# Attention output stored turned and unscaled, with value matmuls issued in pairs and a fourth probability buffer

## Chip, cores and metric

One core of a Trainium2 chip (trn2). The metric is the device time of one execution in microseconds. Before the change it is 1394.89 us, the median of three runs (1394.78 to 1396.25).

## What is computed

Two layers on x of shape (4, 1024, 256), f32. The part that matters here is the first layer's attention and where its result is used:

```python
xn = _layernorm(x)
q, k, v = xn @ Wq, xn @ Wk, xn @ Wv            # 16 heads of 16
a = softmax(where(causal, q k^T / 4, -inf))
s = einsum('blhe,hed->bld', a @ v, Wout)
g = silu(moe(xn))                              # 8 experts, top 2, limited capacity
x = x + s * g
# second layer: linear recurrence, and a gated network with quantised weights
```

The capacity is int(1.25 * 4096 / 8) = 640 rows per expert.

## The kernel before

The program has four stages, each a block of its own with its semaphores: build_project, build_attend, build_experts and build_finish. Every engine walks its own hand-written list, and semaphores (primed at 16) order them.

**Attention.** There are 16 units (4 batch rows x 4 quads of 4 heads). A unit has NS = 12 steps (qc, j): four key tiles for the first half of the queries and eight for the second. Masked steps are narrower (512, 384, 256, 128 columns). For each step and head PE writes a transposed score tile scoreT (L918) into one of NTURNED = 3 PSUM banks; ScalarE takes the exponential into probs (L964); on masked steps POOL cuts the causal triangle (L839). LAG = 2 steps later `values` (L890 to L902) multiplies probs with the values of four heads, in f32, into outps, where row 16 of each head's 17 (VW = DH + 1) holds the sum of weights. In the same slots PE also writes the plain scores of a unit one or two ahead (row_tile, L865 to L874) into one of NSCORE = 3 banks. From these VectorE takes the row maxima (L989 with the causal mask, L993 without), four tiles per slot. At the end of those tiles VectorE splits the maxima in six small steps (split_max), PE turns them (turn_max, L876), ScalarE copies them (L948) and SP writes them into qst (max_rows, L773). A slot s on PE is: for h in 0 to 3, scoreT(s, h), one row_tile, and at h == 2 the value block of step s - 2:

```python
for h in range(4):                               # L914
    scoreT matmul, waits exp_done of three tiles before
    row_tile, waits max_done of three tiles before
    if h == 2 and s >= LAG: values(u, q, s - LAG)
```

At s = 6 and 2 ScalarE copies outps to outT (COPY_OUT, L958), at 7 and 3 PE turns it in four transposes into small (turn_out, L883 to L888), at 8 and 4 VectorE takes the reciprocal of the sums and multiplies (normalise, L1022 to L1031), and SP stores the heads as rows of attn_rows (L791). The weights of expert 0 are split into high and low parts beside the last batch row (PIECE_AT: ScalarE L973, POOL L846).

**Experts.** For each of eight experts: gate and up products, hidden, down, each a product of split f32 parts (split_product, L104 to L109). Between the gates and the down blocks the next expert's queue is turned and split (turn_queue L1219, VectorE split_queue L1343).

**Closing stage.** Its head (`first` of each engine) projects the attention rows with Wout in eight chunks of 512 tokens. For a chunk n, SP loads attn (L1522, two buffers, free when turned), PE turns it with 8 transposes (turn_attn, L1599), ScalarE takes the high part (attn_hi, L1693), VectorE the low part (attn_lo, L1778), PE multiplies by Wout (project, L1616), ScalarE keeps the result (L1700). POOL meanwhile issues the gathers of chunks 0 and 1, eight indirect DMAs each (gather, L1559), then waits for VectorE's variance and does the power step and side of front (L1573). VectorE's list is attn_lo(0), attn_lo(1), mix(0), attn_lo(2) to (4), add_first(0), attn_lo(5), variance(0), attn_lo(6), root(0) and scale_rows(0), attn_lo(7), mix(1). When all eight are kept, PE turns xn of chunk 0 (turn_xn, L1621) and the bodies begin.

## Time and profile before

| | us |
|---|---|
| profiled execution, its own time | 1390.35 |
| its span, first to last instruction | 1388.6 |
| median of three runs | 1394.89 |
| PE busy in the span | 1249.5 (90%) |
| VectorE (DVE) busy | 1006.1 (72%) |
| ScalarE (ACT) busy | 701.1 (50%) |
| GpSimd (POOL) busy | 338.7 (24%) |

PE is the matmul engine, PEld its weight loads. Matmuls are pipelined, so their recorded durations overlap: the distance from start to start is what one costs. The same is true of ScalarE's and VectorE's, to a lesser degree. PEclk is the clock granted to PE as a share of 2.4 GHz. "idle before <- X" names what released the engine.

### The profile page before, as it was taken

The page shows a single profiled execution, that of the slowest core. Times are in us where ns is not written, and L with a number is a line of the kernel's source. Part 1 is how long each engine was busy: PE and PEld are TensorE (multiplying, and loading weights), DVE is VectorE, ACT ScalarE, POOL GpSimd, SP SyncE. Part 2 cuts the span into 40 slices and gives each one's busy share as a digit, 9 for nine tenths or more (in the row PEclk, how much of TensorE's full clock was granted, in tenths as well). Part 3 has the DMA queues.
Part 4 walks back from the last instruction along what each step waited for, and adds up shares of the span by engine and source line. Part 5 has one row for each costly group of instructions (what it writes and reads, how often), then busy time and mean ns, then how long its engine had stood idle before and what let it go on. Part 6 is the DMA issues. An engine that isn't in the chain of part 4 may idle for free. (4 is left out here: it accounts for less than half of the span.)

```text
span 1388.6 us, 23173 instructions
## 1 busy us (share of the span) xinstructions
PE 1249.5 (90%) x8203; PEld 885.3 (64%) x8203; DVE 1006.1 (72%) x2607; ACT 701.1 (50%) x1462; POOL 338.7 (24%) x378
## 2 busy tenths in 40 slices
PE   6777547999999999999789999999978789999997
PEld 6666412333333333333289999999967778888887
DVE  7799967999999999988045564555633478888873
ACT  3355302777777777787644454455523433333332
POOL 1066471112111122277400000000030444444110
PEclk9999855999999999999989999999989899999999
DMA  8067798354566446621133123331220712222100
GB/s 299 2 154 177 162 157 166 51 79 63 75 85 87 67 63 84 84 66 52 56 141 129 50 92 118 130 129 39 103 99 32 219 31 62 69 69 70 37 16 31
DMA packets 119443, 128.28 MB, mean 92 GB/s; under 512 B 45140, under 2 KB 96022, under 8 KB 119328
## 3 DMA queue, kind: packets, MB, share of 16 engines
q1 hardware_dynamic: 112704, 112.37, 35.6%
q0 software_dynamic: 6144, 13.65, 3.6%
q10 hardware_dynamic: 480, 0.79, 0.4%
q8 instruction: 65, 1.06, 0.3%
q14 instruction: 50, 0.41, 0.1%
HBM read 85.08 MB, written 44.43 MB: 93 GB/s over the span
## 5 line engine op out<-in xcount | busy, mean ns | idle before, releaser
L964 ACT ACTIVATE probs<-scoreT 128x512 f32<-128x512 f32 (+3 forms) x768 | 329.1, 496 | 127.4 <-PE scoreT L918 122.0
L873 PE MATMUL score<-kst,qst 96*128 96x512 bf16 (+3 forms) x768 | 253.1, 345 | 28.8 <-DMA vst<-v_rows 22.7
L989 DVE CUSTOM_DVE_ANT_0 score<-score,queue 128x512 f32<-128x512 f32 (+3 forms) x512 | 245.4, 506 | 42.1 <-PE score L873 36.4
L918 PE MATMUL scoreT<-qst,kst 99*128 99x512 bf16 (+3 forms) x768 | 240.6, 333 | 10.1 <-issue 6.0
L918 PEld LDWEIGHTS scoreT<-qst,kst 99*128 99x128 bf16 x768 | 74.7, 99 | 189.8 <-ACT probs L964 135.1
L993 DVE TENSOR_REDUCE rowmax<-score 128x1 f32<-128x512 f32 x256 | 175.6, 686 | 6.8 <-PE score L873 6.7
L899 PE MATMUL outps<-probs,vst 128*17 128x512 f32 (+3 forms) x1536 | 161.9, 493 | 2.4 <-POOL probs L839 1.7
L839 POOL TENSOR_SCALAR_AFFINE_SELECT probs<-probs 128x512 f32<-128x512 f32 x128 | 81.9, 640 | 330.7 <-ACT probs L964 330.6
L873 PEld LDWEIGHTS score<-kst,qst 96*128 96x128 bf16 x768 | 76.1, 99 | 92.0 <-DMA vst<-v_rows 23.1
L1300 ACT CAST hhi<-hidden 128x320 fp32r<-128x320 f32 x128 | 59.0, 461 | 125.4 <-DVE hidden L1355 125.4
L1359 DVE TENSOR_TENSOR hlo<-hidden,hhi 128x320 fp32r<-128x320 f32 x128 | 65.1, 509 | 77.8 <-ACT hhi L1300 77.8
L1355 DVE TENSOR_TENSOR hidden<-act_out,ups 128x320 f32<-128x320 f32 x128 | 62.3, 487 | 62.7 <-ACT act_out L1296 40.3
L1206 POOL TENSOR_SCALAR fresh<-fresh 128x1536 f32<-128x1536 int32 x2 | 8.2, 4096 | 327.6 <-DMA fresh<-in_L_attn_Wout 327.6
L1725 ACT CAST fhhi<-fhidden 128x512 fp32r<-128x512 f32 x48 | 29.8, 621 | 86.3 <-DVE fhidden L1857 86.3
L989 DVE DVE_READ_ACCUMULATOR2_ANT rowmax<- 128x1 f32 x512 | 72.7, 142 | 0.0
L107 PE MATMUL yps<-split,fhhi 128*128 128x256 f32 x224 | 65.0, 290 | 6.8 <-DVE fhlo L1780 4.6
L1569 POOL DMA_INDIRECT answer<-answers,index x64 | 63.4, 991 | 23.5 <-issue 17.1
L819 POOL DMA_INDIRECT queues<-xn_all,slots x64 | 63.1, 986 | 15.5 <-issue 14.1
L899 PEld LDWEIGHTS outps<-probs,vst 128*17 128x17 f32 x1536 | 25.8, 95 | 62.8 <-ACT probs L964 45.8
L108 PE MATMUL yps<-split,fhlo 128*128 128x256 f32 x224 | 64.3, 287 | 0.0
L109 PE MATMUL yps<-split,fhhi 128*128 128x256 f32 x224 | 64.2, 287 | 0.0
L1296 ACT ACTIVATE act_out<-gps 128x320 f32<-128x320 f32 x128 | 55.5, 433 | 5.4 <-PE gps L109 5.4
(287 smaller groups left out, 3226.8 us busy)
## 6 DMA issues: line engine op xcount, KB each, us to landing
qk_parts<-parts SPq DMA_DIRECT2D x32, 384.0 KB, 2.7
qst<-qk_parts SPq DMA_DIRECT2D x96, 128.0 KB, 7.4
kst<-qk_parts SPq DMA_DIRECT2D x90, 128.0 KB, 7.9
fresh<-in_L_ffn_wg SPq DMA_DIRECT2D x8, 1024.0 KB, 7.1
fresh<-in_L_ffn_wu SPq DMA_DIRECT2D x8, 1024.0 KB, 9.1
raw<-in_L_ffn_wd SPq DMA_DIRECT2D x8, 1024.0 KB, 11.3
queues<-zeros SPq DMA_DIRECT2D x10, 512.0 KB, 7.1
queue<-queues SPq DMA_DIRECT2D x8, 640.0 KB, 5.1
```

The source lines that it names most:

```text
L107: nc.tensor.matmul(out, left[0], right[0], start=first, stop=False)
L108: nc.tensor.matmul(out, left[1], right[0], start=False, stop=False)
L109: return nc.tensor.matmul(out, left[0], right[1], start=False, stop=last)
L839: nc.gpsimd.affine_select(out=tile, in_=tile, compare_op=ALU.is_ge, fill=0.0, base=0, pattern=[[0, 4], [1, P]], channel_multiplier=-1).the ...
L873: nc.tensor.matmul(bank[:, 0:width], qst[q][0:STACK, h, qt * P:(qt + 1) * P], kst[q][0:STACK, h, k0:k0 + width], start=True, stop=True).th ...
L899: mm = nc.tensor.matmul(outps[32 * h:32 * h + VW, off:BANK], vst[q][:, j, h * VW:(h + 1) * VW], probs[s % 3][:, h, off:BANK], start=j == 0 ...
L918: nc.tensor.matmul(scoreT[m % NTURNED][:, off:BANK], kst[q][:, h, j * P:(j + 1) * P], qst[q][:, h, qc * BANK + off:(qc + 1) * BANK], start ...
L964: nc.scalar.activation(probs[s % 3][:, h, off:BANK], scoreT[m % NTURNED][:, off:BANK], ACT.Exp).then_inc(exp_done, 1)
L989: nc.vector.tensor_tensor_reduce(out=bank, in0=bank, in1=causal[:, BANK - width:BANK], scale=1.0, scalar=-3e38, op0=ALU.add, op1=ALU.max, ...
L993: nc.vector.tensor_reduce(top, bank, AX.X, ALU.max).then_inc(max_done, 1)
L1359: nc.vector.tensor_tensor(hlo[:, f, cols], hidden[n % 2][:, :], hhi[:, f, cols].bitcast(F32), ALU.subtract).then_inc(hlo_done, 1)
L1569: nc.gpsimd.indirect_dma_start(answer[k][s][:, t, :], None, g.answers, bass.IndirectOffsetOnAxis(ap=index[s][:, k, t:t + 1], axis=0)).then ...
```

## The change

Attention: values are issued in pairs. At h == 2 of an odd slot s come the value blocks of steps s - 3 and s - 2, at even slots none. probs has four buffers. turn_out and normalise go, the store runs one slot earlier and writes outT as it is, head by head, to attn_t (16 x 512) and the sums to weight_sums (1 x 512): 8 DMAs where 1 stood. TAIL goes from 5 to 4, which shifts the slots of the splitting pieces by one. Experts: the sums of weights are loaded as 128 x 512, turned into reciprocals by VectorE behind the gates of expert 0, and stored to shares. Closing stage: attn is loaded already turned (256 x 512), with the shares broadcast over the 16 rows of each head in two more DMAs. POOL multiplies them (scale_attn); turn_attn goes. The split weights of matrix 2 get a tile of their own (late), and queue lives to the end of the program.

```diff
+NPROBS = 4
-TURN_OUT = {TPC + LAG + 1: 0, LAG + 1: 1}
-NORMALISE = {TPC + LAG + 2: 0, LAG + 2: 1}
+KEEP_OUT = {TPC + LAG + 1: 0, LAG + 1: 1}
-TAIL = LAG + 3
+TAIL = LAG + 2
...
-                    if s in NORMALISE:
+                    if s in KEEP_OUT:
...
-                            sp.wait_ge(heads_step, PRIME + ((i * QUADS + done) * 2 + qc + 1) * 2)
+                            sp.wait_ge(out_copied, PRIME + (i * QUADS + done) * 2 + qc + 1)
...
+                            for h in range(4):
+                                head = 4 * q + h
+                                sp.dma_start(g.attn_t[head * DH:(head + 1) * DH, tokens],
+                                             outT[qc][32 * h:32 * h + DH, :]).then_inc(out_kept[qc], 16)
+                                sp.dma_start(g.weight_sums[head:head + 1, tokens],
+                                             outT[qc][32 * h + DH:32 * h + VW, :]).then_inc(out_kept[qc], 16)
...
-                    pe.wait_ge(heads_step, PRIME + (2 * u - 1) * 2)
+                    pe.wait_ge(max_copied, PRIME + u)
...
-                        if h == 2 and s >= LAG and exists(i, unit):
-                            values(u, q, s - LAG)
-                        if h == 2 and s < LAG and exists(i, unit - 1):
-                            values(u - 1, (unit - 1) % QUADS, NS + s - LAG)
+                        if h == 2 and s % 2 == 1:
+                            for past in (s - LAG - 1, s - LAG):
+                                if past >= 0 and exists(i, unit):
+                                    values(u, q, past)
+                                if past < 0 and exists(i, unit - 1):
+                                    values(u - 1, (unit - 1) % QUADS, NS + past)
...
+                        act.wait_ge(out_kept[half], PRIME + KEPT * (u - half))
                         nc.scalar.copy(outT[half][:, :], outps[:, :]).then_inc(out_copied, 1)
                     if exists(i, unit):
-                        act.wait_ge(pv_done, PRIME + u * NS + s - 2)
+                        act.wait_ge(pv_done, PRIME + u * NS + s - NPROBS + 1)
...
...
@@ experts, VectorE @@
+                    if e == 0:
+                        dve.wait_ge(sums_in, PRIME + 16)
+                        nc.vector.reciprocal(sums[:, :], sums[:, :]).then_inc(sums_turned, 1)
                     if more:
                         split_queue(e + 1, 0)
...
@@ closing stage, SP @@
-                    sp.wait_ge(attn_turned, PRIME + n - 1)
...
+                    sp.wait_ge(alo_done, PRIME + n - 1)
+                    sp.dma_start(attn[s][:, :, :], g.attn_t[:, rows_of(n)].rearrange("(c p) t -> p c t", p=P)).then_inc(attn_in[s], 16)
+                    for c in range(KC):
+                        heads = g.shares[c * P // DH:(c + 1) * P // DH, rows_of(n)]
+                        sp.dma_start(shares[s][:, c, :], heads.unsqueeze(1).broadcast_to([P // DH, DH, CHUNK])).then_inc(attn_in[s], 16)
...
@@ closing stage, POOL @@
+                def scale_attn(n, s, i):
+                    pool.wait_ge(attn_in[s], PRIME + 16 * (1 + KC) * (i + 1))
+                    nc.gpsimd.tensor_tensor(attn[s][:, :, :], attn[s][:, :, :], shares[s][:, :, :], ALU.mult).then_inc(attn_scaled, 1)
+
                 def first():
+                    scale_attn(0, 0, 0)
                     gather(0, 0, 0)
+                    scale_attn(1, 1, 0)
+                    scale_attn(2, 0, 1)
                     nc.gpsimd.memset(rstd_power[:, :], -0.5).then_inc(power_set, 1)
                     pool.wait_ge(power_set, PRIME + 1)
+                    scale_attn(3, 1, 1)
                     gather(1, 1, 0)
+                    for n in range(B, 2 * B):
+                        scale_attn(n, n % 2, n // 2)
...
@@ closing stage, PE @@
-                    turn_attn(0, 0, 0)
-                    for i in range(0, B - 1):
-                        for s in range(2):
-                            turn_attn(i * 2 + s + 1, 1 - s, turn(s, i))
-                            project(i * 2 + s, s)
-                    turn_attn(2 * B - 1, 1, B - 1)
-                    for s in range(2):
-                        project(2 * B - 2 + s, s)
+                    for n in range(2 * B):
+                        project(n, n % 2)
```

ScalarE's attn_hi and VectorE's attn_lo read attn in SBUF where they read the transposes in PSUM.

## Rows read from the trace of the kernel before

**Rows 1.** Windows by stage; columns: us, busy us of each engine, PEclk, DMA, GB/s.

```profile
230.80:697.70 466.90, 448.74 (x3152) 159.03 (x3152) 391.31 (x1327) 344.61 (x823) 135.31 (x180) 0.99 0.46 71
...
1072.00:1127.20 55.20, 39.43 (x277) 37.51 (x278) 24.88 (x47) 20.15 (x21) 27.10 (x30) 0.85 0.54 160
```

**Rows 2.** Windows of one steady unit, cut after every second value block.

```profile
435.16:439.89 4.73, 4.51 (x36) 1.48 (x32) 4.32 (x16) 3.07 (x10) 1.27 (x2) 1.00 0.77 117
439.89:444.38 4.49, 4.49 (x40) 1.95 (x36) 4.41 (x17) 3.37 (x8) 0.64 (x1) 1.00 1.07 119
444.38:449.72 5.34, 5.34 (x36) 1.65 (x32) 4.75 (x14) 5.06 (x11) 0.00 (x0) 1.00 1.09 122
449.72:455.43 5.71, 5.71 (x41) 2.02 (x37) 5.21 (x22) 4.15 (x9) 0.64 (x1) 1.00 0.31 72
455.43:459.67 4.24, 4.22 (x36) 1.52 (x32) 3.85 (x15) 2.30 (x8) 1.27 (x2) 1.00 0.04 8
459.67:463.66 3.99, 3.99 (x36) 1.54 (x32) 3.77 (x12) 3.31 (x8) 1.27 (x2) 1.00 0.00 0
```

**Rows 3.** Timeline of PE in that unit: start, us, what [idle before].

```profile
445.77 0.38 PE L873 MATMUL score<-kst,qst 96*128 96x512 bf16 x1
446.08 1.05 PE L899 MATMUL outps<-probs,vst 128*17 128x512 f32 x8
447.07 0.39 PE L918 MATMUL scoreT<-qst,kst 99*128 99x512 bf16 x1
...
450.03 0.60 PE L887 MATMUL small<-ident,outT 128*128 128x128 f32 x4
450.47 0.38 PE L918 MATMUL scoreT<-qst,kst 99*128 99x512 bf16 x1
```

**Rows 4.** Timeline of ScalarE there.

```profile
442.86 2.56 ACT L964 ACTIVATE probs<-scoreT 128x512 f32<-128x512 f32 x5 [0.28 <-PE scoreT L918]
445.32 0.58 ACT L958 COPY outT<-outps 128x512 f32<-128x512 f32 x1
```

**Rows 5.** Timeline of VectorE there.

```profile
445.47 0.69 DVE L993 TENSOR_REDUCE rowmax<-score 128x1 f32<-128x512 f32 x1
446.07 0.42 DVE L989 CUSTOM_DVE_ANT_0 score<-score,queue 128x256 f32<-128x256 f32 x1
...
446.41 0.68 DVE L993 TENSOR_REDUCE rowmax<-score 128x1 f32<-128x512 f32 x1
```

**Rows 6.** Groups by line, VectorE: busy us, mean ns, idle before.

```profile
L1026 DVE RECIPROCAL recip<-small 128x16 f32<-128x16 f32 x32 | 8.1, 255 | 32.9 <-PE small L887 32.9
```

**Rows 7.** Timeline of the end of attention.

```profile
692.40 0.36 SPq L791 DMA_DIRECT2D attn_rows<-heads  x1
```

**Rows 8.** Timeline of POOL in the head of the closing stage.

```profile
1075.70 0.19 POOL L1564 COPY index<-slots 128x8 uint32<-128x8 uint32 x1 [46.12 <-issue]
...
1086.56 0.13 POOL L1589 MEMSET rstd_power<- 128x4 f32 x1
...
1110.95 1.06 POOL L1575 TENSOR_TENSOR power<-fvar,rstd_power 128x4 f32<-128x4 f32 x1 [13.21 <-DVE fvar L1808]
1114.30 2.42 POOL L1578 TENSOR_TENSOR side<-fxn,dmat 128x1024 f32<-128x1024 f32 x1 [2.29 <-DVE fxn L1827]
```

**Rows 9.** DMA issues: KB each, median us to landing.

```profile
state<-attn_rows SPq DMA_DIRECT2D x8, 512.0 KB, 4.7
```

**Rows 10.** Timeline of VectorE, ScalarE and PE there.

```profile
1090.29 1.30 DVE L1770 TENSOR_SCALAR answer<-answer,share 128x256 f32<-128x256 f32 x4 [4.07 <-DMA answer<-answers,index]
...
1091.45 1.02 ACT L1696 CAST fhhi<-ftps 128x1024 fp32r<-128x1024 f32 x1
...
1093.60 1.22 DVE L1780 TENSOR_TENSOR fhlo<-ftps,fhhi 128x1024 fp32r<-128x1024 f32 x1
...
1115.27 1.47 DVE L1766 COPY share<-weights 128x8 f32<-128x8 f32 x1
...
1119.59 1.10 PE L1626 MATMUL ftps<-ident,fxn 128*128 128x128 f32 x8 [1.10 <-ACT projected L1700]
```

More of the change, by code:

```diff
@@ L75, in parts @@
     def parts(g, m):
-        return g.split[:, m, :], g.split[:, MATS + m, :]
+        return (g.split[:, m, :], g.split[:, 2 + m, :]) if m < 2 else (g.late[:, 0, :], g.late[:, 1, :])
 def build_constants(nc, ctx, g):
@@ L699, in build_attend @@
         vst = [sb(f"vst{q}", [P, QT, 4 * VW], F32) for q in range(QUADS)]
-        probs = [sb(f"probs{n}", [P, 4, BANK], F32) for n in range(3)]
+        probs = [sb(f"probs{n}", [P, 4, BANK], F32) for n in range(NPROBS)]
         rowmax = [sb(f"rowmax{n}", [P, 2, 4, QT], F32) for n in range(2)]
@@ L705, in build_attend @@
         outT = [sb(f"outT{n}", [P, BANK], F32) for n in range(2)]
-        recip = sb("recip", [P, TPC, 4], F32)
-        heads = [sb(f"heads{n}", [P, TPC, 4 * DH], F32) for n in range(2)]
         score = [psum(f"score{n}", [P, BANK]) for n in range(NSCORE)]
@@ L737, in build_attend @@
         out_copied = sem("out_copied")
-        out_turned = sem("out_turned")
-        heads_step = sem("heads_step")
-        heads_out = [sem(f"heads_out{n}") for n in range(2)]
+        out_kept = [sem(f"out_kept{n}") for n in range(2)]
         LOADS = 2 * len(TERMS) + 1
         MAXSTEPS = 6
+        KEPT = 16 * 2 * 4
         def slots(eng, slot):
@@ L881, in turn_max @@
                                         g.identb[:, :]).then_inc(max_turned, 1)
-                def turn_out(u, qc):
-                    pe.wait_ge(out_copied, PRIME + 2 * u + qc + 1)
-                    pe.wait_ge(heads_step, PRIME + (2 * u + qc) * 2)
-                    for t in range(TPC):
-                        mm = nc.tensor.transpose(small[:, t, :], outT[qc][:, t * P:(t + 1) * P], g.ident[:, :])
-                    mm.then_inc(out_turned, 1)
                 def values(u, q, s):
@@ L963, in slot @@
                             act.wait_ge(scoreT_done, PRIME + u * 4 * NS + m + 1)
-                            nc.scalar.activation(probs[s % 3][:, h, off:BANK], scoreT[m % NTURNED][:, off:BANK],
+                            nc.scalar.activation(probs[s % NPROBS][:, h, off:BANK], scoreT[m % NTURNED][:, off:BANK],
                                                  ACT.Exp).then_inc(exp_done, 1)
@@ L1036, in slot @@
                     ahead, tiles = tiles_beside(s)
-                    if s in NORMALISE and exists(i, unit - NORMALISE[s]):
-                        normalise(u - NORMALISE[s], NORMALISE[s])
                     split = {FIRST_TILES - 1: [[], [], [], [0]], FIRST_TILES: [[1], [2], [3, 4, 5], []]}.get(s)
@@ L1124, in build_experts @@
         next_lo = sem("next_lo")
+        sums_in = sem("sums_in")
+        sums_turned = sem("sums_turned")
+        sums_out = sem("sums_out")
         weights = (wg, wu, wd)
@@ L1172, in body @@
                         load_weights(e + 1)
-                    else:
+                    if e == 0:
+                        sp.wait_ge(sums_turned, PRIME + 1)
+                        sp.dma_start(g.shares.rearrange("h (a t) -> (h a) t", a=P // H), sums[:, :]).then_inc(sums_out, 16)
+                    if not more:
                         load_next()
@@ L1444, in build_finish @@
         gps, ups = [[bank[:, n, :] for n in range(2)] for bank in (gate_bank, up_bank)]
-        attn = [state[s][:, :, :].rearrange("p c (a d) -> p (c a) d", d=D) for s in range(2)]
+        attn = state
+        shares = [g.queue[:, 0:TPC, :].rearrange("p a d -> p (a d)").rearrange("p (c t) -> p c t", c=KC), sb("shares1", [P, KC, CHUNK])]
         ahi, alo = [[part[:, s * KC:(s + 1) * KC, :] for s in range(2)] for part in (hhi, hlo)]
-        attn_ps = [tps, gate_bank]
         proj_ps = [yps, up_bank[:, :, :].rearrange("p b (a d) -> p (b a) d", d=D)]
@@ L1779, in attn_lo @@
                     dve.wait_ge(ahi_done, PRIME + n + 1)
-                    nc.vector.tensor_tensor(alo[s], attn_ps[s][:, :, :], ahi[s].bitcast(F32), ALU.subtract).then_inc(alo_done, 1)
+                    nc.vector.tensor_tensor(alo[s], attn[s][:, :, :], ahi[s].bitcast(F32), ALU.subtract).then_inc(alo_done, 1)
                 def add_first(n, s, i):
```

64 lines of the change are left out of this document (24 added, 40 removed).

## The prediction

> **What bounds the kernel now.** I read the stages first, by windows [rows 1]. Attention takes 230.8 to 697.7 us. PE is busy 448.7 of its 466.9 us and VectorE 391.3; ScalarE follows with 344.6. The head of the closing stage, up to the first body, is 1072.0 to 1127.2 us, and there nobody is full. The experts and the closing bodies lie outside these two windows, and the change hardly touches them.
>
> Then one steady unit, 28.50 us, cut at the first scoreT matmul after every second value block [rows 2], since that is where the new order will cut it. In the third and fourth stretch PE never stops. In the fifth and sixth VectorE is nearly as full (3.85 of 4.24, 3.77 of 3.99). So the bound shifts inside a unit: PE on the full-width steps, PE and VectorE together on the diagonal ones. ScalarE has 7.2 us to spare in a unit (21.27 busy of 28.50), but it gets its work from three score banks only.
>
> PE's order [rows 3]: the last score matmul before the value block starts at 445.77, the block at 446.08, the next scoreT at 447.07. Streaming alone would be 0.22 us for the former (512 columns at 2.4 GHz, the clock granted there is 1.00) and 0.85 us for four passes of 512. So entering and leaving a value block costs 0.09 + 0.14 = 0.23 us, and each block starves the others for about a microsecond. The four transposes of outT push the next scoreT from 450.03 to 450.47, 0.44 us. ScalarE starts five exponentials of 512 from 442.86 on and its copy at 445.32, so one per 0.49 us (each runs about 0.60, overlapping the next); its copy, recorded at 0.58, I take at the same 0.47 [rows 4]. VectorE takes 0.60 us for a reduce of 512 and 0.34 for a masked 256 [rows 5].
>
> **What the change gives PE.** It removes 32 blocks of four transposes, 32 x 0.44 = 14 us. It issues 96 pairs of value blocks where 192 single ones stood; if a pair pays entry and exit once, 96 x 0.23 = 22 us. The ends for that second block are 0 and 22 us; I take the full saving, as nothing lies between two alike blocks. Also gone from VectorE are 32 reciprocals of 0.255 us [rows 6] and 32 multiplies, which never was the whole bound. If PE were all that mattered, attention would be 36 us shorter.
>
> The Trainium skill (TensorEngine Tiling (Array Packing), Key Properties) says that changing the tiling mode drains TensorE. The 0.23 us of the rows agrees with it, and by that rule alone the time would fall by those 22 us; the sum here goes on without it.
>
> **What pairing takes.** NSCORE and NTURNED stay at three. PE is now away for 2 x 0.85 + 0.14 = 1.84 us instead of 0.99. In that time ScalarE can have three tiles in hand at most, and afterwards PE has eight scoreT and eight score matmuls to issue before the next pair. The fourth probability buffer does not help here: probs frees exponentials from the value blocks, whereas what runs dry are the scoreT banks. I walk one full-width pair (value steps 4 and 5), from T = 0, the scoreT matmul (5,3) behind the pair before. Exponential 0 starts at 0.43 (0.39 for the matmul, then the semaphore; 0.05 is my allowance for each), the outT copy sits behind it at 0.91, exponentials 1 to 7 start at 1.38, 1.86, 2.34, 2.82, 3.30, 3.78, 4.26. The scoreT matmul k waits for the end of exponential k-3. So number 4 can start at 1.98 + 0.05 = 2.03 (PE alone would be there at 1.59), number 7 at 3.47. Then a score matmul of 0.22, entry 0.09, and the pair 1.84: the next T is 5.84. Now it is 5.34, the third row of [rows 2]. Without the copy it would be 5.37. ScalarE is limiting, waiting 1.2 us with empty banks.
>
> The other stretches walked in the same way, with VectorE's row_tile reads against its three banks too (pitches 0.60, 0.34, and by interpolation 0.61, 0.49, 0.27 for masked 512, 384, 128): value steps 6 and 7, 5.90 against 5.71 (turn_max waits for split_max, which comes 1.36 us after the second reduce; no value block covers this now); 8 and 9, 4.89 against 4.24 (VectorE: 3.8 us of reads, then the gap); 10 and 11, 4.12 against 3.99; 0 and 1, 4.88 against 4.73; 2 and 3, 4.06 against 4.49, where the removed transposes show. Sum 29.7 against 28.5. Times 16 units: **+19 us**. Its ends are -36 us (the PE view) and +41 us (19 + 22 if the second block pays its own entry).
>
> Smaller terms of attention. The eight splitting copies of the last row move from even to odd slots, right behind the value pair where ScalarE is late: some of 8 x 0.49, I take **+2**, ends 0 and 4. SP gets 16 store DMAs per unit for 2, at 0.36 us each [rows 7] 5.8 us on a queue that has 13 loads and 3 row-maximum DMAs of that kind per 28.5 us. The queue stays free, and the maxima, due at the next unit, stand behind only 8 stores. At the very end transposes, reciprocal and multiply go (1.5 us), while 8 issues of 0.36 replace 1: +2.5 on the chain, net **+1**, ends 0 and 3.
>
> **Experts.** One reciprocal of 128x512 stands between hlo and the queue split of expert 1. The nearest row is the 128x16 one at 0.255 us [rows 6]. By proportion the upper end is 32 x 0.255 = 8.2 us, the lower end a 512-wide pass, 0.69 [rows 5]. An instruction of 16 elements is mostly fixed cost, so the value is nearer the lower end; I take 3 us. PE works on the first down block beside the first us of it, so the term is **+2**, ends 0 and 7. The 256 KB load and store and the wait of SP behind them lie beside 40 us of gates.
> The Trainium skill (VectorE: DVE Perf Modes, on the eight ALU slices) says that reciprocal is an iterative divide with a repeat count of 8; at 0.96 GHz the estimate from it is 4.3 us, a term of 3 us instead of 2, and no row shows the wide one.
>
> **Head of the closing stage.** This is the term that I trust most. Now PE turns a chunk as soon as it lands, and POOL only issues gathers. One gather, from its index copy at 1075.70 to the memset behind it at 1086.56, holds POOL for 10.9 us [rows 8]. The new scale_attn is a 128x1024 f32 tensor_tensor on POOL, of the kind recorded at 2.42, for which I allow 2.7 [rows 8]. Eight of them, two gathers and the power step (1.1) stand in one queue: 8 x 2.7 + 2 x 10.9 + 1.1 = 44.5 us; the first loads are issued by 1074 and land in 4.7 us [rows 9], so it begins near 1078.5 and ends at 1123, where the power step now ends at 1112.0 [rows 8]. That is the lower end, +11 us. On top come loads: attn has two buffers, and chunk n+2 is loaded only after alo(n), with that landing for 512 KB, and now twice the bytes in three DMAs. The loop is scale 2.7, hi 1.02, lo 1.22 [rows 10], load 4.7: 9.6 us per two chunks. The walk: scale 0 at 1078.5, gather 0 until 1092.2, scales 1 and 2 until 1097.6, mix(0) on VectorE (3.3 us, now 1090.29 to 1093.60 [rows 10]) until 1101, scale 3 after its load 1102 to 1104.7, gather 1 until 1115.6, scales 4 and 5 until 1121, scale 6 1125 to 1128, scale 7 1131 to 1134, power, root, rows and alo(7) until 1138, project(7) and its copy until 1142. The transposes of xn start at 1119.59 now [rows 10]. **+22 us**, and +1 for a PE that comes to them less warm: the granted clock is already 0.85 in this stretch [rows 1]. The upper end is +33. The removed transposes bring nothing here: PE will wait in any case.
>
> **Sum:** 19 + 2 + 1 + 2 + 23 = +47 us on the profiled execution, 1390.35 us (span 1388.6 plus 1.75 around it), so 1437.4. It lies 4.5 us under the median of the three runs, 1394.89; I forecast on the median, 1394.9 + 47 = **1442 us**.
>
> **Rivals.** First, **PE alone is the bound in attention**, and the three banks carry ScalarE and VectorE over 1.84 us. For it: PE is busy 28.25 us of the 28.50 of the unit (the PE column of [rows 2] added up). Against: the walk, which gives today's 5.34 for the third stretch when single blocks are put in. Then -36 + 1 + 2 + 23 = -10 us, 1385, faster; it decides if scoreT(7,3) follows (5,3) by under 4.9 us. Chance 0.11. Second, **banks and saving cancel**: attention stays at 28.5 us a unit and only the head costs: 1394.9 + 28 = 1423; it needs each walk wrong by 0.2 us. Chance 0.14. Third, **the second value block pays its own entry**: 19 + 22 in attention, 1464. For it: nothing shows two such blocks in a row except at the end of the stage. Chance 0.1. Fourth, **port lock in the head**. At 1115.27 VectorE's copy of eight columns took 1.47 us and ended at 1116.74, when POOL's tensor_tensor (1114.30 + 2.42) ended [rows 8, 10]. New alo reads attn from SBUF and not from PSUM, so if it is held likewise by the scale of the next chunk, up to 2 us for some of eight chunks and likewise the mix steps: +6, 1448. Chance 0.1. The Trainium skill (SBUF — State Buffer, Who interferes with whom) states such an exclusive lock for a VectorE operation with two SBUF inputs against a POOL operation; the row agrees on a copy, and no row shows the two-input case. That the change does not do what it says (the pairs separated by waits on mask or exponential) I give 0.02: step s-2 is finished long before.
>
> **How the numbers follow.** Forecast 0.53, the others as above. The range takes in the forecast with its unknown terms and the second and fourth rival, and leaves out the first and part of the third: 1405 to 1468. A difference of 0.2% (2.8 us) is about what a measurement of this kernel can tell from none. The first rival is the faster case, 0.11 with the first two read as centres of a spread; 0.04 falls within; slower 0.85.
>
> **What the new profile would show.** Right: a unit of 29 to 30.5 us; two value blocks back to back with no entry between, scoreT behind them waiting on probs further on; ScalarE idle about 1.2 us after each pair; POOL in one unbroken chain from 1078 + shift on, PE waiting for fhlo in the head, xn's transposes 45 us or more after the stage starts. Wrong: a unit under 28 us; POOL's scale at 1.3 us or under; or gathers overtaking the scales. What would upset it most is three banks that keep ScalarE fed through a whole pair.

## The result, and the profile after

The changed kernel takes 1446.41 us (median of four runs, 1443.33 to 1448.11) against 1394.84 us for the kernel before in the same comparison: ratio 1.0366, interval 1.0347 to 1.0385. It is 51.6 us slower. The profiled execution took 1448.11 us with a span of 1446.4.

First the windows by stage of the changed kernel (columns as in [rows 1]): attention from the first scoreT matmul to the last copy of outT; the experts, from the first transposes of the queue to the last down block; the head of the closing stage, from the first load of attention output to the first transpose of the normalised rows; the closing bodies.

```profile
232.10:712.30 480.20, 446.23 (x3023) 153.87 (x3023) 365.41 (x1263) 337.62 (x822) 134.87 (x180) 0.99 0.44 69
719.90:1093.30 373.40, 359.54 (x2612) 356.98 (x2612) 201.58 (x340) 176.38 (x379) 12.24 (x3) 0.97 0.28 98
1097.20:1178.70 81.50, 35.62 (x193) 34.21 (x193) 27.84 (x46) 18.62 (x20) 42.29 (x32) 0.66 0.54 151
1186.60:1446.40 259.80, 250.58 (x1485) 219.03 (x1483) 204.11 (x356) 86.03 (x127) 72.35 (x59) 1.00 0.17 48
```

The same cuts in the kernel before give 459.5, 371.7, 46.4 and 261.4 us. So attention lost 20.7 us, the experts 1.7, the head 35.0, and the bodies won 1.6. That last difference does not follow the change: in every kernel below the bodies take either 261.3 to 261.7 or 259.8 to 260.0 us, with the old attention as with the new. In attention PE, VectorE and ScalarE are all less busy than before, over a longer time: nobody got more work, everybody waits more. In the head PE is busy for 35.6 of 81.5 us, where it was 34.2 of 46.4, and its mean granted clock is 0.66, not 0.85.

Windows of one steady unit of attention, cut as [rows 2]:

```profile
476.20:481.05 4.85, 4.40 (x36) 1.56 (x33) 4.33 (x15) 2.68 (x9) 1.27 (x2) 1.00 0.78 113
481.05:485.14 4.09, 4.09 (x36) 1.78 (x32) 3.71 (x14) 3.71 (x8) 0.64 (x1) 1.00 1.10 121
485.14:491.05 5.91, 5.61 (x36) 1.52 (x33) 4.58 (x14) 4.62 (x10) 0.00 (x0) 1.00 1.08 123
491.05:496.99 5.94, 5.30 (x37) 1.64 (x33) 4.62 (x19) 3.97 (x9) 0.63 (x1) 1.00 0.21 68
496.99:501.95 4.96, 4.49 (x37) 1.60 (x33) 3.90 (x14) 2.43 (x8) 1.27 (x2) 1.00 0.02 3
501.95:506.04 4.09, 4.09 (x36) 1.79 (x33) 3.66 (x13) 3.49 (x8) 1.27 (x2) 1.00 0.00 0
```

Only the second stretch is shorter than before (4.09 against 4.49: the transposes are gone). PE no longer fills the third and fourth stretch. The timeline of PE shows turn_max in the fourth stretch and then a pair, and the timeline of ScalarE what the pair does to it:

```profile
494.30 0.26 PE L881 MATMUL small<-identb,maxparts 128*96 128x128 bf16 x1 [0.64 <-DVE maxparts L1014]
...
494.84 0.38 PE L875 MATMUL score<-kst,qst 96*128 96x512 bf16 x1
495.15 1.91 PE L894 MATMUL outps<-probs,vst 128*17 128x512 f32 x16
496.99 0.34 PE L913 MATMUL scoreT<-qst,kst 99*128 99x384 bf16 x1
```

```profile
487.97 2.11 ACT L958 ACTIVATE probs<-scoreT 128x512 f32<-128x512 f32 x4
491.48 2.94 ACT L958 ACTIVATE probs<-scoreT 128x512 f32<-128x512 f32 x6 [1.39 <-PE scoreT L913]
...
497.37 1.32 ACT L958 ACTIVATE probs<-scoreT 128x384 f32<-128x384 f32 x4 [1.58 <-PE scoreT L913]
```

The pair keeps PE from 495.15 to 496.99, 1.84 us: two times 0.85 and one exit of 0.14. Before it lie 0.09 us of entry (494.84 to 495.15 less the 0.22 of a score matmul). ScalarE ran dry for 1.39 us behind the pair before, and for 1.58 behind this one, each time until a new scoreT tile. And at turn_max PE waits 0.64 us for the last of VectorE's six small splitting steps, a wait that the same matmul does not have in the unit of [rows 2].

In the experts, timeline of VectorE, then of PE:

```profile
756.73 3.35 DVE L1358 RECIPROCAL sums<-sums 128x512 f32<-128x512 f32 x1
759.99 0.69 DVE L1334 TENSOR_TENSOR qlo<-tps,qhi 128x256 fp32r<-128x256 f32 x2
```

```profile
760.41 0.44 PE L1213 MATMUL tps<-ident,queue 128*128 128x128 f32 x2 [1.97 <-DVE qlo L1334]
```

The wide reciprocal takes 3.35 us, and PE stands 1.97 us for the queue split behind it.

The head, timeline of POOL (the eight answer gathers of each chunk are left out):

```profile
1108.01 2.34 POOL L1584 TENSOR_TENSOR state<-state,queue 128x1024 f32<-128x1024 f32 x1 [54.48 <-DMA queue<-shares_t]
1110.29 0.19 POOL L1559 COPY index<-slots 128x8 uint32<-128x8 uint32 x1
...
1121.80 2.36 POOL L1584 TENSOR_TENSOR state<-state,shares 128x1024 f32<-128x1024 f32 x1
1125.70 3.02 POOL L1584 TENSOR_TENSOR state<-state,queue 128x1024 f32<-128x1024 f32 x1 [1.54 <-DMA queue<-shares_t]
...
1133.99 2.40 POOL L1584 TENSOR_TENSOR state<-state,shares 128x1024 f32<-128x1024 f32 x1 [5.23 <-DMA shares<-shares_t]
...
1160.62 2.36 POOL L1584 TENSOR_TENSOR state<-state,queue 128x1024 f32<-128x1024 f32 x1 [8.87 <-DMA queue<-shares_t]
1166.40 2.37 POOL L1584 TENSOR_TENSOR state<-state,shares 128x1024 f32<-128x1024 f32 x1 [3.43 <-DMA shares<-shares_t]
1168.73 1.06 POOL L1570 TENSOR_TENSOR power<-fvar,rstd_power 128x4 f32<-128x4 f32 x1
```

and of SP, with the loads that these wait for:

```profile
1097.25 0.37 SPq L1516 DMA_DIRECT2D state<-attn_t  x1
...
1099.55 2.63 SPq L1519 DMA_DIRECT2D shares<-shares_t  x2
...
1117.25 0.37 SPq L1516 DMA_DIRECT2D state<-attn_t  x1
...
1126.52 0.37 SPq L1516 DMA_DIRECT2D state<-attn_t  x1
...
1157.55 0.36 SPq L1516 DMA_DIRECT2D state<-attn_t  x1
```

POOL's chain, which was to be unbroken, has gaps: scale 0 begins 10.8 us after its load is issued (1097.25 to 1108.01), scale 2 8.45 us (1117.25 to 1125.70), scale 3 7.5, scale 7 8.85. Where POOL waits, the load is the longest link, not the multiplication. VectorE meets POOL there (timeline of VectorE):

```profile
1126.41 2.38 DVE L1757 COPY share<-weights 128x8 f32<-128x8 f32 x1
...
1137.50 1.23 DVE L1771 TENSOR_TENSOR fhlo<-state,fhhi 128x1024 fp32r<-128x1024 f32 x1 [4.31 <-ACT fhhi L1687]
1150.56 2.28 DVE L1771 TENSOR_TENSOR fhlo<-state,fhhi 128x1024 fp32r<-128x1024 f32 x1 [11.84 <-ACT fhhi L1687]
```

The copy of eight columns lasts until 1128.79, when POOL's multiplication (1125.70 + 3.02) ends, and the low part that met the multiplication of 1149.39 takes 2.28 us instead of 1.23.

### The profile page after: what moved, and what is told of

It is laid out like the page before. It is cut to its first block and busy times, and to the rows that moved or that the text cites. A ratio compares the mean times of both kernels' runs of the same rounds, so it can differ in the third digit from the quotient of the medians.

```text
span 1446.4 us, 22937 instructions
## 1 busy us (share of the span) xinstructions
PE 1246.9 (86%) x8011; PEld 879.0 (61%) x8011; DVE 987.6 (68%) x2544; ACT 695.5 (48%) x1462; POOL 358.7 (25%) x386
## 3 DMA queue, kind: packets, MB, share of 16 engines
q1 hardware_dynamic: 100576, 117.36, 35.6%
## 5 line engine op out<-in xcount | busy, mean ns | idle before, releaser
L958 ACT ACTIVATE probs<-scoreT 128x512 f32<-128x512 f32 (+3 forms) x768 | 322.3, 510 | 155.3 <-PE scoreT L913 148.7
L875 PE MATMUL score<-kst,qst 96*128 96x512 bf16 (+3 forms) x768 | 256.3, 346 | 34.7 <-DMA vst<-v_rows 23.0
L913 PE MATMUL scoreT<-qst,kst 99*128 99x512 bf16 (+3 forms) x768 | 246.8, 335 | 23.3 <-ACT probs L958 14.6
L894 PE MATMUL outps<-probs,vst 128*17 128x512 f32 (+3 forms) x1536 | 145.2, 495 | 0.7 <-POOL probs L841 0.7
L894 PEld LDWEIGHTS outps<-probs,vst 128*17 128x17 f32 x1536 | 35.4, 97 | 72.8 <-issue 36.5
L107 PE MATMUL yps<-late,fhhi 128*128 128x256 f32 x192 | 53.7, 280 | 2.3 <-DVE fhlo L1853 2.3
L108 PE MATMUL yps<-late,fhlo 128*128 128x256 f32 x192 | 53.6, 279 | 0.0
L109 PE MATMUL yps<-late,fhhi 128*128 128x256 f32 x192 | 53.6, 279 | 0.0
```

The costliest lines, as they stand in the source:

```text
L107: nc.tensor.matmul(out, left[0], right[0], start=first, stop=False)
L108: nc.tensor.matmul(out, left[1], right[0], start=False, stop=False)
L109: return nc.tensor.matmul(out, left[0], right[1], start=False, stop=last)
L875: nc.tensor.matmul(bank[:, 0:width], qst[q][0:STACK, h, qt * P:(qt + 1) * P], kst[q][0:STACK, h, k0:k0 + width], start=True, stop=True).th ...
L894: mm = nc.tensor.matmul(outps[32 * h:32 * h + VW, off:BANK], vst[q][:, j, h * VW:(h + 1) * VW], probs[s % NPROBS][:, h, off:BANK], start=j ...
L913: nc.tensor.matmul(scoreT[m % NTURNED][:, off:BANK], kst[q][:, h, j * P:(j + 1) * P], qst[q][:, h, qc * BANK + off:(qc + 1) * BANK], start ...
```

## The experiments

Attention and head are cut as above, from the profiled execution of each kernel. The ratio is to the kernel before, measured beside it, with its interval. Two kernels were run once and leave out the right normalisation: e6_shares_once and e11_distinct.

| kernel | median us | ratio | attention | head |
|---|---|---|---|---|
| before | 1394.84 | 1 | 459.5 | 46.4 |
| after | 1446.41 | 1.0366 (1.0347 to 1.0385) | 480.2 | 81.4 |
| e1_single | 1418.14 | 1.0185 (1.0153 to 1.0217) | 443.9 | 83.7 |
| e2_pair_only | 1436.47 | 1.0309 (1.0283 to 1.0335) | 501.3 | 48.4 |
| e3_turned4 | 1439.93 | 1.0329 (1.0303 to 1.0356) | 469.8 | 80.8 |
| e4_score4 | 1438.78 | 1.0316 (1.0295 to 1.0336) | 472.1 | 82.0 |
| e5_scale_vector | 1458.70 | 1.0471 (1.0444 to 1.0498) | 477.4 | 90.2 |
| e6_shares_once | 1441.98, one run | | 477.5 | 76.6 |
| e7_deep | 1436.43 | 1.0303 (1.0284 to 1.0323) | 480.3 | 66.2 |
| e8_single_deep4 | 1392.90 | 0.9997 (0.9982 to 1.0012) | 440.0 | 67.4 |
| e10_spread_pe | 1413.99 | 1.0146 (1.0129 to 1.0163) | 439.6 | 85.7 |
| e11_distinct | 1422.34, one run | | 477.3 | 56.4 |
| e12_spread_order | 1385.02 | 0.9943 (0.9922 to 0.9964) | 439.8 | 56.6 |
| e13_copies_outer | 1391.34 | 0.9978 (0.9967 to 0.9989) | 440.3 | 63.5 |

**Undo the pairing alone.**

```diff
-                        if h == 2 and s % 2 == 1:
-                            for past in (s - LAG - 1, s - LAG):
...
+                        if h == 2 and s >= LAG and exists(i, unit):
+                            values(u, q, s - LAG)
```

> The changed kernel with its value blocks single again (step s-2 at h == 2 of every slot), all else as changed. My theory (a pair leaves three score banks dry): the full-width stretches are PE's again and lose only the transposes, so the stretches are about 4.7, 4.05, 5.34, 5.5, 4.24 and 4.0 us, a unit 27.9 us instead of 29.83, and the time 1415 us. Rival (pairing saves 0.23 us each time and what costs is elsewhere in the change): a unit of 31 us or more and about 1465 us.

The unit came to 27.55 us. Windows of its third and fourth stretch:

```profile
468.41:473.75 5.34, 5.34 (x36) 1.65 (x32) 4.75 (x14) 5.04 (x11) 0.00 (x0) 1.00 1.09 118
473.75:478.94 5.19, 5.19 (x38) 1.63 (x34) 4.72 (x20) 3.96 (x9) 0.64 (x1) 1.00 0.37 97
```

PE is full again in both. Against the kernel before the third is the same, and the fourth has lost the transposes (5.19 against 5.71). So the turned store alone saves 15.6 us of attention, where 14 had been counted, and pairing costs 36.3 us on top of it (443.9 to 480.2). By stretches of the unit that is +0.12, +0.04, +0.57, +0.75, +0.72 and +0.10 us.

**The pairing alone**, in the kernel before, with four probability buffers; the last split matrix gets its storage later, to make room.

```diff
+NPROBS = 4
...
-                        if h == 2 and s >= LAG and exists(i, unit):
-                            values(u, q, s - LAG)
+                        if h == 2 and s % 2 == 1:
+                            for past in (s - LAG - 1, s - LAG):
...
```

> The kernel before with nothing but the pairing: value steps s-3 and s-2 at odd slots, four probability buffers, and the late tile for matrix 2 so that they fit. The transposes, normalise, the row store and the old head stay. My theory: a unit of 30.1 to 30.7 us (the paired walk of 29.8 plus what part of 2 x 0.44 us of transposes ScalarE and VectorE don't hide), head and experts unchanged, about 1423 us. Rival, PE alone bounds attention: 28.5 - 1.4 us a unit, about 1373 us. Rival, banks and saving cancel: 1395 us.

The direction is right, the size was not: the unit takes 31.37 us. Windows of the second and the fourth stretch:

```profile
462.66:467.35 4.69, 4.62 (x40) 2.00 (x37) 4.27 (x16) 3.81 (x8) 0.64 (x1) 1.00 1.10 119
473.26:480.14 6.88, 5.67 (x42) 2.11 (x38) 5.52 (x21) 4.08 (x9) 0.66 (x1) 1.00 0.19 41
```

Those are the stretches with transposes of outT (x40 and x42 matmul rows instead of x36 and x37) and the normalising on VectorE: 0.60 and 0.94 us more than in the changed kernel. The other four are the changed kernel's to 0.02 us. The expectation had allowed 0.88 us for both places, the transposes alone (2 x 0.44). Nothing hides them here, and in the fourth stretch PE also waits 1.07 us at turn_max instead of 0.64.

**A fourth bank, first for scoreT, then for score.** The bank of `small`, which only turn_max still used, became a fourth scoreT (or score) bank, and turn_max borrowed a scoreT bank.

```diff
-NTURNED = 3
+NTURNED = 4
```

> The changed kernel with a fourth scoreT bank; the turned maxima go into a scoreT bank instead of one of their own. My theory says that the stretch of value steps 4 and 5 is held by ScalarE through the three scoreT banks: 5.91 to about 5.4 us, while those held by VectorE's score banks (8 and 9, 10 and 11, 0 and 1, 2 and 3) stay within 0.1 us. A unit of 29.3 us, 1438 us. Rival, the depth of the banks is not what limits: no stretch moves, 1446 us.

```diff
-NSCORE = 3
+NSCORE = 4
```

> The changed kernel with a fourth score bank for VectorE's reads (scoreT keeps three); the turned maxima go into a scoreT bank. My theory, stretch by stretch: what VectorE held gets shorter (8 and 9 4.95 to about 4.6, 0 and 1 4.85 to about 4.5, 10 and 11 4.09 to about 4.0), the one that ScalarE holds (4 and 5, 5.91) and the one that turn_max holds (6 and 7, 5.94) stay. A unit of 29.0 us, about 1433 us. Rival, one engine alone is short of banks: then after the fourth scoreT bank took only 0.5 us from the stretch 4 and 5, nothing moves here, 1446 us.

Windows: the third stretch of the kernel with four scoreT banks, then the first and fifth of the one with four score banks.

```profile
483.47:488.89 5.42, 5.42 (x36) 1.84 (x33) 4.50 (x14) 4.65 (x10) 0.00 (x0) 1.00 1.08 120
```

```profile
471.26:475.78 4.52, 4.23 (x36) 1.41 (x33) 4.33 (x15) 2.68 (x9) 1.27 (x2) 1.00 0.77 112
...
491.73:496.42 4.69, 4.37 (x36) 1.62 (x32) 3.90 (x14) 2.32 (x8) 1.27 (x2) 1.00 0.02 4
```

Each bank mends just the stretches that were put down to its reader: a scoreT bank the third (5.91 to 5.42, PE full), where ScalarE starves; a score bank the first (4.85 to 4.52) and fifth (4.96 to 4.69), where VectorE does. The units, 29.33 and 29.26 us, were expected at 29.3 and 29.0. So in these three stretches the number of tiles in flight while PE is away is a limit, as the walk said. It is not the whole cost of pairing. A fourth bank returns 0.49 of the 0.57 us that pairing costs the third stretch, but 0.27 of the 0.72 of the fifth. The fourth stretch (5.95 in both) is mended by neither. It holds the wait of 0.64 us for turn_max, which e1_single does not have; that this wait makes up most of its 0.75 us is argued from the trace, as no kernel removes it alone, and in these two kernels turn_max itself takes a scoreT bank. The kernel with both banks and pairs was not run.

**The multiplication on VectorE, POOL only gathers.**

```diff
+                def scale_attn(n):
+                    dve.wait_ge(attn_in[n % 2], PRIME + 16 * (1 + KC) * (n // 2 + 1))
+                    nc.vector.tensor_tensor(attn[n % 2][:, :, :], attn[n % 2][:, :, :], shares[n % 2][:, :, :], ALU.mult).then_inc(attn_scaled, 1)
...
+                        if n + 1 < 2 * B:
+                            scale_attn(n + 1)
                         attn_lo(n, n % 2)
```

> The changed kernel with scale_attn on VectorE, one chunk ahead of attn_lo; POOL has its gathers alone, as before the change. My theory, the POOL queue plus loads of 8 us in a loop of two buffers: the queue goes, the loop stays at 1.2 + 1.0 + 1.2 + 8 us per two chunks, so the turning of xn comes about 57 us after the first load instead of 81.4, time about 1422 us. Rival, the loads alone bound the head: under 5 us gained, 1441 us or more. Rival, POOL alone: the head is back at 46 us, 1411 us.

Wrong, and in the other direction: 90.2 us. With two buffers the load of chunk n+2 waits for the low part of n, which I had put behind the scaling of n+1, which waits for its own load. So loads no longer overlapped: from the third on the chunks followed each other in 8.9 to 10.5 us, 6.6 to 8.1 of it from load issue to scaling. That freed POOL and made the kernel slower; POOL's queue was not the bound I had made of it.

**Shares loaded for the first two chunks only.** The later chunks are multiplied with these old shares.

```diff
+                    if isinstance(n, int) and n >= 2:
+                        return
                     for c in range(KC):
```

> The changed kernel, but the shares are loaded for chunks 0 and 1 only and used for all eight, so the load of chunks 2 to 7 is 512 KB in one DMA instead of 1 MB in three; the normalisation of these chunks is left out of what is computed rightly. If the broadcast loads are what made the loop longer than I had it (7.5 to 9 us instead of 4.7), the four waits of POOL for them shrink by 3 to 4 us each where they end last: the turning of xn comes 68 to 72 us after the first load instead of 81.4. If the POOL queue alone counts, 80 us.

Where POOL waited for a load, it shortened to 3.7 to 4.3 us from issue to scaling, but the head only to 76.6, less than I had expected. In this order POOL's queue with its two gathers is next in line, and the first scaling still came 11.2 us after the first load.

**Four buffers, the small vectors first, and the multiplication on VectorE.**

```diff
-                    sp.wait_ge(alo_done, PRIME + n - 1)
+                    sp.wait_ge(alo_done, PRIME + n - 3)
```

> The changed kernel with scale_attn on VectorE and four buffers each for attn and shares (on tiles that the head does not use), the small vectors loaded first. No load waits for alo of two chunks before. If the loop through two buffers is what held the last run of this kind, the head is now bound by moving 8 MB of attn and shares beside 2 MB of gathers at the 220 to 250 GB/s seen there: xn is turned about 50 us after the first load, against 90 in that run and 81.4 in the changed kernel, and the time is 1414 us. If SP or ScalarE's list held it, it stays over 75 us.

Half of it: the head took 66.2 us. Four loads are issued from the start, and the first four scalings still come 6.8 to 8.2 us apart (two rows are with e11_distinct, below). That points at the transfer itself.

**The helpful edits together**: single value blocks, turned store, a fourth score bank, the deep head, and the reciprocal in eight slices beside the splits of the gates.

```diff
+                        if isinstance(e, int) and e == 0 and 4 <= n < 12:
+                            part = slice((n - 4) * 64, (n - 3) * 64)
+                            dve.wait_ge(sums_in, PRIME + 16)
+                            nc.vector.reciprocal(sums[:, part], sums[:, part]).then_inc(sums_turned, 1)
```

> The best of the parts: turned store, single value blocks, a fourth score bank, scale_attn on VectorE with four buffers, and the reciprocal of the experts cut into eight slices between the gates of expert 0. From the parts: attention 27.55 us a unit or a little less with the bank (27.0), -15 to -24 us on the kernel before; head +4; experts 0: 1375 to 1384 us, faster than before. If the deep buffers do not help the head, about 1415 us.

Attention is 19.5 us under the kernel before, the experts are back at 371.4, and the head gives all of it back (+21). No difference to the kernel before can be told (0.9982 to 1.0012); what is missing is the head alone.

**The same loads from distinct rows**, in e7_deep. The shares are replaced by rows of the attention output, so the kernel leaves the normalisation out:

```diff
-                        heads = g.shares[c * P // DH:(c + 1) * P // DH, rows_of(n)]
-                        sp.dma_start(shares[s][:, c, :], heads.unsqueeze(1).broadcast_to([P // DH, DH, CHUNK])).then_inc(attn_in[s], 16)
+                        sp.dma_start(shares[s][:, c, :], g.attn_t[c * P:(c + 1) * P, rows_of(n)]).then_inc(attn_in[s], 16)
```

> The kernel of e7_deep with the two share loads of a chunk reading 128 distinct rows of 2 KB each instead of 8 rows repeated 16 times (same bytes into the same buffers; the output is then scaled by wrong values, which leaves the shares out). Theory A (bytes pace the loads): start of the closing stage stays within 2 us of the 66.2 us of e7_deep, total 1434 to 1438 us. Theory B (16 reads of one row in DRAM are what is slow): a load of 1 MB comes down from 7 to 9 us to some 5 us, the start to 52 to 58 us, total 1422 to 1428 us.

Timeline of VectorE and one window of e7_deep:

```profile
1107.94 1.26 DVE L1761 TENSOR_TENSOR state<-state,queue 128x1024 f32<-128x1024 f32 x1 [5.33 <-DMA queue<-shares_t]
1116.14 1.23 DVE L1761 TENSOR_TENSOR state<-state,shares 128x1024 f32<-128x1024 f32 x1 [6.94 <-DMA shares<-shares_t]
```

```profile
1108.00:1120.00 12.00, 1.44 (x6) 1.45 (x7) 3.56 (x3) 2.09 (x2) 9.01 (x11) 0.50 0.98 260
```

and the same two of e11_distinct:

```profile
1103.41 1.23 DVE L1760 TENSOR_TENSOR state<-state,queue 128x1024 f32<-128x1024 f32 x1 [2.59 <-DMA queue<-attn_t]
1107.03 1.25 DVE L1760 TENSOR_TENSOR state<-state,shares 128x1024 f32<-128x1024 f32 x1 [2.39 <-DMA shares<-attn_t]
```

```profile
1104.00:1111.00 7.00, 1.53 (x7) 1.54 (x8) 3.36 (x4) 2.09 (x2) 5.32 (x7) 0.50 1.04 381
```

Equal bytes, and 3.6 us from the first scaling to the second instead of 8.2; 381 GB/s instead of 260 with the DMA share near 1 in both. The head fell to 56.4 us. The bytes are not the bound, the way they are read is. As the outermost count of the source rose with it from 8 to 128, this run does not tell whether the repeated rows are slow, as theory B has it, or the few outermost rows. And 10 us of the head over the kernel before (46.4) stay even so.

**The same rows with the 16 copies outermost**, in e8_single_deep4.

```diff
-                        sp.dma_start(shares[s][:, c, :], heads.unsqueeze(1).broadcast_to([P // DH, DH, CHUNK])).then_inc(attn_in[s], 16)
+                        sp.dma_start(shares[s][:, c, :], heads.unsqueeze(0).broadcast_to([DH, P // DH, CHUNK])).then_inc(attn_in[s], 16)
...
-                    sp.dma_start(attn[s][:, :, :], g.attn_t[:, rows_of(n)].rearrange("(c p) t -> p c t", p=P)).then_inc(attn_in[s], 16)
+                        sp.dma_start(attn[s][:, c, :], g.attn_t[c * P:(c + 1) * P, rows_of(n)].rearrange("(h e) t -> e h t", e=DH)).then_inc(attn_in[s], 16)
```

> The kernel of e8_single_deep4 with the rows of a chunk in another order of partitions (offset in the head first, head second, for the attention output, the shares and the output weights alike), so that the source of a share load is written as 16 copies of 8 rows instead of 8 rows of 16 copies. Bytes, rows and repetition stay: each row is still read 16 times. Only the outermost count of the source pattern goes from 8 to 16 (and a chunk has four loads of 256 KB instead of 512 + 2 x 256). e11_distinct had changed repetition and outermost count (8 to 128) at once. Theory 1 (the outermost count of 8 is what slows the load): the first scalings follow each other by 3.6 to 4.5 us as in e11_distinct instead of 8.2 as in e7_deep, the start of the closing stage falls from 67.4 to 56 to 60 us, total 1380 to 1386 us, below the kernel before. Theory 2 (reading one row 16 times is what slows it): the first scalings stay 7 to 8 us apart, the start 65 to 69 us, total 1390 to 1395 us. The Trainium skill (DMA: Bandwidth & Descriptors, Why a DMA increments its semaphore by 16 and not by 1) says that a DMA is spread over as many engines, at most 16, as divide the outermost count of both patterns, which would be 8 before and 16 here; it speaks for theory 1.

Timeline of VectorE in e8_single_deep4, then in e13_copies_outer:

```profile
1067.03 1.22 DVE L1762 TENSOR_TENSOR state<-state,queue 128x1024 f32<-128x1024 f32 x1 [6.95 <-DMA queue<-shares_t]
1074.96 1.23 DVE L1762 TENSOR_TENSOR state<-state,shares 128x1024 f32<-128x1024 f32 x1 [6.71 <-DMA shares<-shares_t]
```

```profile
1066.21 1.23 DVE L1767 TENSOR_TENSOR state<-state,queue 128x1024 f32<-128x1024 f32 x1 [4.93 <-DMA queue<-shares_t]
1072.41 1.22 DVE L1767 TENSOR_TENSOR state<-state,shares 128x1024 f32<-128x1024 f32 x1 [4.98 <-DMA shares<-shares_t]
```

6.2 us apart instead of 7.9, a head of 63.5 instead of 67.4: between the two theories. What did vanish is the jam on SP's queue: issues that took up to 4.7 us for two loads take mostly 0.6 us each. First e8_single_deep4, then e13_copies_outer:

```profile
1068.12 4.71 SPq L1521 DMA_DIRECT2D side<-shares_t  x2
```

```profile
1068.16 0.60 SPq L1526 DMA_DIRECT2D side<-shares_t  x1
```

The edit as a whole wins 1.7 of the 4.3 us that lie between 7.9 and the 3.6 of distinct rows. These are single distances; the next ones are 6.2, 5.3 and 3.6 us. The rule of the Trainium skill (DMA: Bandwidth & Descriptors, Why a DMA increments its semaphore by 16 and not by 1), by which 8 outermost rows use 8 engines, agrees in direction. The other 2.6 us belong to reading a row 16 times or to the permuted rows of the attention load, which came with this edit; no run parts these two, and if the permuted rows cost something, the outermost count is worth more than 1.7.

**Shares spread by PE.** In e8_single_deep4 a chunk's shares come as 16 rows, 32 KB, and a matrix of ones and zeros spreads them in PSUM.

```diff
+                    for c in range(KC):
+                        mm = nc.tensor.matmul(spread_ps[n % 2][:, c, :],
+                                              select[:, c * P // DH:(c + 1) * P // DH, :].rearrange("p a b -> p (a b)"),
+                                              shares[n % 4], start=True, stop=True)
```

> The kernel of e8_single_deep4 with one thing changed: the shares of a chunk come as 16 rows (32 KB) and TensorE spreads them over the 256 rows of the chunk with a matrix of ones and zeros (two f32 matmuls of 512 columns into a bank pair that the change had freed), and VectorE multiplies out of PSUM. Theory (the bytes of the broadcast shares, 512 KB a chunk beside 512 KB of attention output, pace the closing stage's start: 4 buffers did not help): a chunk's loads fall from 1 MB to 0.53 MB, so the start of the closing stage falls from 67.4 us to 48 to 54 us (46.4 before the change, plus 8 multiplications of 1.2 us on VectorE of which half is hidden). Attention stays at 440 us. Total 1392.9 - 16 = 1374 to 1381 us, ratio 0.986 to 0.990: faster than before. Rival (the half-rate TensorE and the queues of VectorE pace it, the bytes do not): TensorE gets two more f32 matmuls a chunk, about 3.4 us each chunk at the low clock, and the start stays at 64 us or grows: 1390 to 1400 us.

Not the 48 to 54 us of the theory: the head took 85.7 us, and the kernel is slower by 21 us than e8_single_deep4, though behind the first chunk's no load is waited for any more. Timeline of PE:

```profile
1087.00 2.02 PE L1603 MATMUL gate_bank<-side,select 16*128 16x512 f32 x4
1091.54 0.58 PE L107 MATMUL yps<-split,fhhi 128*128 128x256 f32 x1 [2.52 <-DVE fhlo L1783]
1096.96 2.16 PE L1603 MATMUL ftps<-queue,select 16*128 16x512 f32 x4
```

The period is 10 us, 1087.00 to 1096.96, and its ring is my own order: spread n+1 (2.0), its scaling (1.2), the low part of n behind that on VectorE (1.2), the projection of n (5.4, at a granted clock of 0.50), and only then the next spread. So I exchanged two calls on VectorE:

```diff
-                        if n + 1 < 2 * B:
-                            scale_attn(n + 1)
                         attn_lo(n, n % 2)
+                        if n + 1 < 2 * B:
+                            scale_attn(n + 1)
```

> The kernel of e10_spread_pe with two lines of VectorE's order exchanged: the low part of chunk n now comes ahead of the scaling of chunk n+1. In e10_spread_pe a chunk took 10 us in a ring: spreading of n+1 (2.1) behind the projection of n-1 on TensorE, then the scaling of n+1 (1.2), the low part of n (1.2) and the projection of n (5.2). Theory: the ring opens, TensorE spreads chunk n+1 while VectorE makes the low part, and the chunk costs what TensorE has to do, 5.2 + 2.1 at the low clock and about 2.7 + 1 at the high one, so 4 to 7.3 us: start of the closing stage (first load of attention output to turning of the first rows) 48 to 60 us instead of 85.7, total 1376 to 1388 us, below the kernel before. Rival (the loads or the answers' gathers pace it too): start 62 us or more, 1389 us or more, no better than e8_single_deep4.

The head fell from 85.7 to 56.6 us and the kernel to 1385.02, the only one here whose whole interval lies more than 0.2% below the kernel before: ratio 0.9943 (0.9922 to 0.9964). It keeps the turned store and drops the pairing. Part of the 29 us is the clock: once the ring is open, a projection that took 5.4 us at 0.50 takes 3.0 at 1.00 (1077.62 to 1080.61).

## Why the prediction came out as it did

The forecast, 1442 us in a range of 1405 to 1468, stands against 1446.4. Term by term, against the two profiled executions (57.8 us apart in span, where the medians are 51.6 apart):

**Attention, +19 by the walk, +2, +1: measured +20.7 and +0.2 behind it.** The six stretches were walked as 4.88, 4.06, 5.84, 5.90, 4.89, 4.12 and measured as 4.85, 4.09, 5.91, 5.94, 4.96, 4.09. That pairing does the harm is shown: single blocks give PE back (e1), and the pairing alone costs attention 41.8 us in the kernel before (e2). That empty banks are the way is shown for three of the six stretches (e3, e4); for the fourth, turn_max behind split_max, it rests on the walk and the wait of 0.64 us. The prediction's "waiting 1.2 us with empty banks" is smaller than its own walk gives, where exponential 7 ends at 4.86 and the next can start at 6.27, 1.41 us later; the trace has 1.39. The +2 for the splitting copies did not show: the last four units together grew by 4.3 us, less than four steady ones (5.3), and the longest of them went from 33.9 to 31.3.

**The saving of PE** was there: a pair takes 1.84 us with one entry, as summed. PE was just not what the stage waits for. Rival 1 (1385) falls with the 1.4 to 1.6 us of idle ScalarE behind the pairs and with 5.91 us where it needed under 4.9, rival 2 (1423) with the unit of 29.84, rival 3 (1464) with the 1.84.

**Experts, +2: measured +1.7**, from a reciprocal of 3.35 us where 3 was taken, and a stall of 1.97. With the reciprocal in eight slices (e8_single_deep4) the experts take 371.4 us, as before the change. The Trainium skill (VectorE: DVE Perf Modes, Walkthrough: the 8-slice pipeline in each mode) gave an estimate of 4.3; the trace lies under it.

**The head, +23: measured +35.0.** This is the step that failed, and it was the one called the most trusted. The step reads "the loop is scale 2.7, hi 1.02, lo 1.22, load 4.7": the load was taken from [rows 9], a 512 KB read of plain rows, for twice the bytes, half of them from a broadcast source. It takes 7.5 to 8.9 us where POOL waits for it, and the first 10.8. Set against the walk, moved to the new start, scale 0 begins 5.4 us late and scale 7 ends 10.7 us late. Without the broadcast loads of chunks 2 to 7 (e6_shares_once) the head is 4.8 us shorter, while its first scaling comes as late as before. The rest of the miss lies behind it: turning of xn 9.9 us after the last scaling instead of 8, with the last projection standing behind VectorE's row scaling and running in part at a granted clock of 0.50. The other links were nearly right: 2.35 us for a scale, 11.5 for the first gather. The fourth rival, the port lock, happened as a part, not as a total of its own: the copy of eight columns (2.38, again 2.35 at 1173.05) and one of the low parts (2.28) were held by POOL. What the two add to the head no run tells.

That the forecast came within 5 us is in part luck, as two misses partly cancel: the head cost 12 us more, and the medians lie 6 us nearer to each other than the profiled executions, on which the sum of +47 was built and which lie 57.8 apart.

**Still open:** how the slow read divides between repeated rows and row order, and why the first chunk takes 9 us even in e7_deep, where nothing stands before it but the small vectors (7.0 with distinct rows, in e11_distinct); what holds the fifth stretch beyond its score bank; and the last 10 us of the head, which neither e11_distinct nor e12_spread_order gives back.

## What to carry to other kernels

Before two blocks of an engine are joined to save a switch, count the tiles that its readers can hold while it is away: here 0.23 us of switch was saved per pair, and the third stretch still grew by 0.57 us (5.91 against 5.34), nearly all of which a fourth bank gave back. Look also for what the single blocks used to cover: turn_max lost its cover, and its stretch grew by 0.75. A division moved behind a store comes back as a broadcast at the load, and a load's time must be read from a row with the same pattern, not from one with the same destination. When a step is moved to another engine's queue, write the ring of waits down once: two calls in the wrong order cost 29 us of the head here.

## What was not expected of the hardware

- With loads of 1 MB in flight of which half was rows read 16 times each, the second scaling came 8.2 us (e7_deep) and 7.9 us (e8_single_deep4) behind the first; with distinct rows 3.6 us, with the copies outermost 6.2 us. With 8 outermost, SP needed up to 4.7 us in e8_single_deep4 to issue two such loads; with 16 outermost mostly 0.6 us each.
- A VectorE copy of 128x8 took 2.38 us instead of 0.16 and a 128x1024 subtract of two SBUF inputs 2.28 instead of 1.23 while POOL multiplied; the copy ended with POOL's instruction, the subtract 1.1 us after it, about its own length. The Trainium skill (SBUF — State Buffer, Who interferes with whom) states such a lock for the case of two SBUF inputs, and this trace agrees.
- A reciprocal of 128x512 took 3.35 us, 6.5 ns a column, while one of 128x16 took 0.255 [rows 6].
- PE, waiting for most of the head, was granted 0.66 of its clock on average; a projection of 24 matmuls took 5.4 us at a granted clock of 0.50 (1091.54 to 1096.96 in e10_spread_pe) and 3.0 at 1.00 (1077.62 to 1080.61 in e12_spread_order), which lengthens the ring that PE waits in.
